# A graph attention pass: the order of VectorE's, ScalarE's and the load queue's work within a step

**Profile.** One profiled execution on the slowest core, in us unless ns is written; L12 is line 12 of the kernel. 1 busy time (PEld: TensorE's weight loads), 2 busy tenths in 40 slices (PEclk: granted clock), 3 DMA queues, 4 the chain that ended last, 5 costly groups with the idle time before them and its releaser, 6 DMA issues. The chain is left out here.

```text
span 4608.1 us, 84159 instructions
## 1 busy us (share of the span) xinstructions
PE 3933.8 (85%) x21759; PEld 3450.5 (75%) x21759; DVE 2728.6 (59%) x8724; ACT 1555.9 (34%) x5185; POOL 2714.2 (59%) x2717
## 2 busy tenths in 40 slices
PE   5889998999999998999875787787877878599999
PEld 4767777778777787887764676676766766599999
DVE  5336665656656656556643556566566566477776
ACT  2422221222222212222212344444444444244444
POOL 0037777767777777777745666666666664244444
PEclk9989999999999999999997898888988989799999
DMA  5777788777887777887767778788877786122221
GB/s 174 233 216 244 246 260 250 240 226 247 255 255 249 238 230 247 259 253 249 234 146 191 224 206 202 211 198 222 213 198 219 204 207 173 51 69 70 70 69 57
DMA packets 581844, 922.14 MB, mean 200 GB/s; under 512 B 115683, under 2 KB 431946, under 8 KB 581516
## 3 DMA queue, kind: packets, MB, share of 16 engines
q0 software_dynamic: 156864, 461.03, 35.1%
q1 hardware_dynamic: 283006, 263.09, 21.3%
q10 hardware_dynamic: 141902, 197.19, 12.7%
HBM read 706.83 MB, written 216.03 MB: 200 GB/s over the span
## 5 line engine op out<-in xcount | busy, mean ns | idle before, releaser
L605 POOL DMA_INDIRECT ps_rows<-node_table,sc_idx x1584 | 1498.4, 946 | 877.3 <-issue 383.9
L746 DVE SCALAR_TENSOR_TENSOR sc_unused<-pt_rows,w_sign 128x258 f32<-128x258 f32 x1584 | 654.4, 425 | 846.5 <-PE pt_rows L659 844.8
L659 PE MATMUL pt_rows<-ps_rows,ident 128*128 128x258 f32 x3168 | 989.9, 395 | 193.4 <-DMA ps_rows<-node_table,sc_idx 192.5
L1341 POOL DMA_INDIRECT f_rows<-node_table,mx_idx x792 | 833.3, 1052 | 538.3 <-ACT mx_idx L1434 308.9
L1422 PE MATMUL agg_bank<-f_rows,alpha_hot 128*128 128x256 f32 x3168 | 809.5, 413 | 268.3 <-ACT alpha_hot L1411 268.3
L655 PE MATMUL pt_rows<-pt_block,one_hot 128*128 128x258 f32 x3168 | 979.2, 391 | 0.0
L1422 PEld LDWEIGHTS agg_bank<-f_rows,alpha_hot 128*128 128x128 f32 x3168 | 644.2, 208 | 393.3 <-issue 237.1
L659 PEld LDWEIGHTS pt_rows<-ps_rows,ident 128*128 128x128 f32 x3168 | 596.0, 193 | 348.0 <-DMA ps_rows<-node_table,sc_idx 264.8
L655 PEld LDWEIGHTS pt_rows<-pt_block,one_hot 128*128 128x128 f32 x3168 | 574.2, 194 | 63.4 <-DMA pt_block<-pt_table 0.3
L1411 ACT ACTIVATE alpha_hot<-alpha_hot,alpha 128x128 f32<-128x128 f32 x1584 | 482.7, 389 | 194.4 <-DVE alpha L1391 194.4
L620 PEld LDWEIGHTS node_sums<-hi_hot,lo_hot 128*128 128x128 f32 x3168 | 448.9, 197 | 36.2 <-issue 4.7
(11 more groups left out here) (245 smaller groups left out, 5051.4 us busy)
## 6 DMA issues: line engine op xcount, KB each, us to landing
kept_rows<-ps_rows SPq DMA_DIRECT2D x396, 256.0 KB, 5.3
f_rows<-kept_rows ACTq DMA_DIRECT2D x66, 1536.0 KB, 13.4
sc_dst_row<-local_flat ACTq DMA_DIRECT2D x66, 768.0 KB, 4.8
ps_rows<-node_table,sc_idx POOLq DMA_INDIRECT x1584
lo_row<-lo_flat SPq DMA_DIRECT2D x33, 768.0 KB
node_table<-proj ACTq DMA_DIRECT2D x98, 258.0 KB, 2.5
tokens<-tok SPq DMA_DIRECT2D x32, 768.0 KB
pt_block<-pt_table SPq DMA_DIRECT2D x132, 129.0 KB
```

The lines of the kernel that those rows point to most:

```text
L605: gp.indirect_dma_start(ps_rows[r // 2][:, q % 2, 0:(h + 1) * FW], None, pair_rows if h else node_table, bass.IndirectOffsetOnAxis(ap=idx[ ...
L659: pe.matmul(pt_rows[r][:, 0:FW], ident[:, :], ps_rows[q % ring // 2][:, q % 2, 0:FW], start=False, stop=True).then_inc(z_ok, 1)
L746: dve.scalar_tensor_tensor(unused[r][:, :], pt_rows[r][:, 0:FW], 0.0, w_sign[:, :], ALU.max, ALU.mult, accum_out=e_all[:, bass.ds(n, 1)]). ...
L1341: gp.indirect_dma_start(f_rows[q][:, k, :], None, node_table, bass.IndirectOffsetOnAxis(ap=idx[q][:, k:k + 1], axis=0)).then_inc(gathered[ ...
```

**Timings so far.**

| what | before |
|---|---|
| median of 3 runs | 4606.76 us (4600.84 to 4608.41) |
| profiled execution, its own time | 4609.88 us |
| its span | 4608.1 us |
| PE busy | 3933.8 us (85%) |
| DVE busy | 2728.6 us (59%) |
| ACT busy | 1555.9 us (34%) |
| POOL busy | 2714.2 us (59%) |
| second pass, products of the stretches | 2475.5 to 3909 us |
| 3043 to 3086 us: PE busy, granted clock, DMA share, GB/s | 34.83 us, 0.90, 0.77, 205 |
| first and second of the sums' stores in that step, issued | 3052.68 us and before 3062.5 us |
| low numbers' load in that step, issued | 3065.53 us |

**Computes.**

```python
e_exp = jnp.exp(e - m[src])
denom = segment_sum(e_exp, src)
alpha = e_exp / denom[src]
agg = segment_sum(feature[src] * alpha[:, None], dst)
x = x + agg @ W_fc.T + b_fc                    # residual
f = layernorm(x)
logits = softmax(relu(f @ router_w1 + router_b1) @ router_w2 + router_b2)
top_w, top_i = top_k(logits, 2)                # then the two experts of each node
```

**Patch.** It reorders work within a step of the second pass and leaves the arithmetic alone. On VectorE the weights of the next step's stretch 0 are made at the end of a step, between its two raw one-hots, ahead of the residual; the normalisation comes behind the weights of stretch 1. On ScalarE the square root moves from the end of a step into the next one, behind the weighting of stretch 0. On the synchronous queue the low numbers are loaded between the stores of stretches 0 and 1, and no longer behind the batch's loads.

```diff
@@ sync queue, step(g)
                             stretch_store(sp, g, 0)
+                            if not isinstance(g, int) or g < steps - 1:
+                                load_lo(sp, g + 1)
                             stretch_store(sp, g, 1)
                             if not isinstance(g, int) or g > 0:
                                 hold(sp, agg_stored, 16 * (QUARTERS * g + 2))
                                 load_batch(sp, g - 1)
-                            if not isinstance(g, int) or g < steps - 1:
-                                load_lo(sp, g + 1)
@@ scalar, step(g)
                                 stretch_hot(act, g, 0, 1)
+                            if route:
+                                root_of(act, g - 2)
+                            if more:
                                 stretch_hot(act, g, 1, 0)
...
                                 stretch_evict(act, g, 2)
-                            if late and (more or g == steps):
-                                root_of(act, g - 1)
@@ vector, step(g)
                             if more:
-                                stretch_alpha(dve, g, 0)
+                                stretch_found(dve, g, 0)
+                                stretch_lo(dve, g, 1)
+                                stretch_alpha(dve, g, 1)
                             if route:
                                 normal(dve, g - 2)
                             if more:
-                                stretch_found(dve, g, 0)
-                                stretch_lo(dve, g, 1)
-                                stretch_alpha(dve, g, 1)
                                 stretch_raw(dve, g, 2)
...
                                 stretch_raw(dve, g + 1, 0)
+                                stretch_alpha(dve, g + 1, 0)
                                 stretch_raw(dve, g + 1, 1)
@@ vector, before the first step
-                        for q in range(PARTS):
-                            stretch_raw(dve, 0, q)
+                        stretch_raw(dve, 0, 0)
+                        stretch_alpha(dve, 0, 0)
+                        stretch_raw(dve, 0, 1)
```

**After the run.** Faster: a run takes 2.4% less time than it did.

The changed kernel takes 4494.02 us (median of 3 runs, 4491.77 to 4502.24) against 4606.76 us. The ratio is 0.9763, with an interval from 0.9739 to 0.9786: 112.7 us gained where 222 us were forecast, and above the range's upper end of 4470 us.

A forecast was written before the change was run, and what follows sets the result against it. The prediction took TensorE to set the second pass's pace, with a gap of some 7.5 us a step that VectorE makes. A step going from about 43.5 to 36.5 us saves 224 us over 32 steps: 4385 us, range 4320 to 4470.

The forecast's parts named there:

- 36.5 us had been forecast: Second pass: a step should go from about 43.5 us to 36.5 us, 7 us times 32 steps, 224 us.
- TensorE's gap would go: Ahead of a step's first products: TensorE's wait for ScalarE's weighted one-hots, some 7.5 us a step, goes whole.
- the normalisation behind stretch 1 would cost 1 us a step: VectorE: normalisation now about 6 us into the step, where TensorE's turning needs it; 1 us allowed against the gain.
- its way to a slower kernel of 4650 us: Late stretch 1 gathers hold normalisation and turning; square root's table load adds 33 times 1.3 us; slower, chance 0.04.
- the clock would give time back: TensorE's products behind the gap: 24 took 8.22 us against 5.43 later; some of those 2.8 us should return.
- GpSimd needed 34 us a step: GpSimd's issuing as a near floor: 9.4 us a step waiting for indices leaves about 34 us of issuing.
- the transfers need 35 us a step: Transfers as a near floor: some 206 GB/s over 43.5 us need 35 us at the best slices' 255 GB/s.

**Why the gain was half of what was forecast.**

**The main cause.** The change removed TensorE's gap ahead of each step's first products, and the step then met GpSimd's gathers, which left room for only half of the gap. The gathers are 24 a step, and they sit in a loop: the rows of stretch 1 land, VectorE makes its weights, ScalarE weights its one-hots and only then copies the next indices, and the next 24 gathers start. The changed kernel's step took 40.0 us, where 36.5 us had been forecast. About 2.1 of the missing 3.5 us are a loop through GpSimd and a wait that belongs to it: with the next indices copied ahead of the weighting of stretch 1 and the normalisation put ahead of the weights of stretch 1, the kernel took 4427.5 us and not 4494.0 us, and a step 37.9 us. The rest is GpSimd's own issuing: in that kernel, the one with both further edits, it was occupied for 1223 of the pass's 1252 us. With every placing (the small transfers that write a finished batch's node numbers into the experts' lists) issued twice there, 98 more issues at 1.28 us (125 us), the kernel became slower by 126 us. That is by the ratios, each kernel's time divided by that of the kernel before on the same chip.

**That TensorE's gap would go: right.** Its wait for the weighted one-hots of ScalarE fell from 268.3 to 32.8 us over the pass. The two parts on which this rested are shown as well: the weights of stretch 0 were made before the residual, at 3025.5 us in a step whose look-up products (the look) ended near 3033 us, and VectorE no longer waited for the low numbers. With only their load put back behind the batch's loads, the kernel took 4552.2 us: 58 of the 113 us gained hang on the earlier load.

**That the normalisation behind stretch 1 would cost 1 us a step: wrong.** It was counted as work on VectorE alone, ready about 6 us into the step, where TensorE turns (transposes) the normalised batch. But the weights of stretch 1 ahead of it wait for gathered rows, 136.3 us in the pass against 34.8 us before, and the normalisation waits with them. TensorE stood 140.6 us at the turning over 33 batches, 4.3 us a step. Not all of that was the normalisation's doing: moving it ahead of those weights gave 39 us (4455.1 us), and TensorE still stood 103.5 us at the turning. The prediction had named this wait, as its way to a slower kernel of 4650 us; it came, but did not make the kernel slower.

**That the clock would give time back: wrong in sum.** The products of the stretches became cheaper, as the groups of TensorE in the pass, to 3909 us before the change and to 3797 us after it, show (busy us, mean ns, idle before; each window holds some 31 of the 33 turnings):

```profile
L1422 PE MATMUL agg_bank<-f_rows,alpha_hot 128*128 128x256 f32 x3168 | 809.5, 413 | 268.3 <-ACT alpha_hot L1411 268.3
L1368 PE MATMUL look_bank<-recips,lo_turned 128*128 128x98 f32 x1563 | 187.3, 277 | 4.7 <-DVE lo_turned L1359 4.6
...
L1193 PE MATMUL f_bank<-ident,tok 128*128 128x128 f32 x188 | 25.7, 273 | 0.0
```

```profile
L1368 PE MATMUL look_bank<-recips,lo_turned 128*128 128x98 f32 x1572 | 238.8, 323 | 0.0
...
L1193 PE MATMUL f_bank<-ident,tok 128*128 128x128 f32 x186 | 47.4, 427 | 135.1 <-DVE tok L1184 135.1
```

The products went from 809.5 us to 732.3 us (413 to 384 ns each), but the look went from 187.3 to 238.8 us and the turning from 25.7 to 47.4 us: 77.2 us gained, 73.2 us lost. The slow stretch only moved behind the new gap of some 4 us. The granted clock over the pass rose from 0.89 to 0.92. The Trainium skill (TensorE: Matmul & The Clock Gate, "What's actually happening") says that the array's clock is 2.4 GHz or 1.2 GHz by how busy the engine has been lately; this trace agrees, with the same 24 look products in 2.81 us in mid-stream, at a granted clock of 1.00 (2.4 GHz), and in 5.25 us behind a gap of 3.61 us, at 0.51 (1.2 GHz).

**That GpSimd needed 34 us a step: about right for the kernel before, but it is no fixed floor.** It came from dividing the page's 308.9 us of waiting for indices by 33 steps. In the pass that wait was 243.4 us, 7.4 a step and not 9.4, and a wait of 43.8 us for the placings had been left out; the two slips nearly cancel, which was luck. Counted from its busy time (901.6 us) and its pauses between two issues (245.4 us), GpSimd was occupied for 34.8 us a step. In the changed kernel the same sum is 35.7 us (929.1 and 249.3 us), and with both further edits 37.1 us (965.6 and 257.4 us), each time for the same 863 instructions. With both further edits GpSimd alone thus needs more than the 36.5 us that were forecast. The mean gather took 1052 ns before, 1088 ns after and 1106 ns with both further edits; what made issues longer stands in the last section. The loop came on top: the last gather of stretch 1 was issued 5.0 us before VectorE could use its rows, and GpSimd waited 113.8 us for indices, 3.4 us a step. The Trainium skill (Perfetto Trace Analysis, "DMA Instruction — SWDGE (GPSIMD)") says that the profiled interval of such an instruction ends with its descriptors written and not with the data moved; the trace agrees: the issue took 0.95 us, and the rows were usable 4.0 us after its end.

**That the transfers need 35 us a step: not the limit here.** The kernel with both further edits moved 237 GB/s over its pass, the changed one 225 GB/s, and doubling the placings, nearly without bytes, lengthened the first one while its rate fell to 217 GB/s. (The 255 GB/s that the term rested on are not quite the highest slice of the page, which is 260.)

Two accounts of the missing 109 us were put to the test, and each alone was too simple. Had the normalisation's place been all, moving it would have given 124 to 194 us; it gave 39. Had the loop been all, copying the next indices ahead of the weighting of stretch 1 would have given 94 us; it gave 32 us (27 by the ratios). ScalarE's copy then waited for TensorE's sums, GpSimd still waited 53.7 us for indices, and its gathers had become longer. The doubled placings on the changed kernel cost 68 us by the ratios, where 31 us at most had been expected. They filled 86 of the 113.8 us of waiting, as expected, but took 153 us with their pauses and not 125 us.

What stays open: why the rows of stretch 1 landed sooner with the normalisation moved, what the square root's move and the place of the weights were worth by themselves, and how a kernel with more room on GpSimd would fare. None of these was tried.

**What to carry to other kernels.**

Before a gap is counted as gain, follow each resource that runs beside it round a whole step: take its wait from the steady steps and not from the page's total, and see whether that wait lies in a loop that passes through the engine being sped up. An engine's busy time is no constant either: it can grow when the order of another engine's work changes. An instruction that waits for a gather carries its wait to all that stands behind it in its engine's order, so work that needs no gather goes ahead of it. A copy of the next indices belongs directly behind the event that frees the buffer.

**What was not expected of the hardware.**

A gap half as long cost the same in clock. Before the change TensorE stood 7.98 us in the step shown, and the products behind took 8.22 us for 24, 2.8 us more than at the full clock. Afterwards it stood 3.61 us, and the look behind took 5.25 us, 2.4 us more, with the turning at 1.53 us against 0.82 us, another 0.7 us.

GpSimd's issues of one and the same gather ranged from 0.94 to 2.43 us, and the long ones go with VectorE's work. Three stand in each step shown of the changed kernel:

```profile
3022.16 1.75 DVE L1359 TENSOR_TENSOR lo_turned<-lo_row,look_bank 128x1536 f32<-128x1536 bf16 x1
...
3023.15 0.94 POOL L1341 DMA_INDIRECT f_rows<-node_table,mx_idx  x1 [0.30 <-issue]
3023.84 1.75 DVE L1401 TENSOR_TENSOR alpha_hot<-local_all,iota 128x1536 f32<-128x1536 f32 x1
...
3024.39 2.01 POOL L1341 DMA_INDIRECT f_rows<-node_table,mx_idx  x1 [0.30 <-issue]
...
3025.79 1.75 DVE L1401 TENSOR_TENSOR alpha_hot<-local_all,iota 128x1536 f32<-128x1536 f32 x1
...
3026.70 1.65 POOL L1341 DMA_INDIRECT f_rows<-node_table,mx_idx  x1 [0.30 <-issue]
...
3028.45 0.96 DVE L1162 TENSOR_TENSOR tok<-tok,b_fc 128x768 f32<-128x768 f32 x1
3028.66 1.56 POOL L1341 DMA_INDIRECT f_rows<-node_table,mx_idx  x1 [0.30 <-issue]
```

Each of the three begins while VectorE makes a raw one-hot or adds the bias in the residual, and ends 0.81 us after that instruction (3026.40 against 3025.59 us in the first). Of GpSimd's 863 issues in this pass 155 took over 1.03 us, and all 155 began inside one of these two instructions; two that began there were not longer. In the kernel before it was 127 of 128. Both instructions read two operands from the on-chip memory SBUF. The comparison of the low numbers is as long, but takes one of its two from the accumulator memory PSUM, and the 67 issues that began inside it in this pass took 0.94 to 1.00 us. What the long issues took above 0.95 us each adds up to 81 us before, 110 us after and 145 us with both further edits, and that matches the growth of GpSimd's busy time, 901.6 to 929.1 and 965.6 us. This is read from the traces; no run moved a one-hot away from the gathers to test it.
